# Graph layer with neighbour search: 160 instead of 144 blocks of the second product beside the scores, three quarters of each pair split by GpSimd

## What was changed

Forty steps instead of 36 are done beside the scores, so 160 blocks (80 chains) instead of 144, and 96 remain for the tail. In each of these chains GpSimd splits three half blocks, the second half of the first block and both halves of the second, instead of two. The units are done in a fixed order of turns, in which split and f32 units alternate; the first block is given back after the sixth unit (before: the fourth), the second after the eighth. `ahigh` keeps its two halves, now used round robin. The low part of the scaled rows is a new tile of full group size, the scaled rows are split two scans later than they are scaled, and the last two sums of neighbours in the tail are done one by one at the end instead of in the loop.

```diff
-HEAD_STEPS = 36
+HEAD_STEPS = 40
...
+    TURNS = [(0, 2), (0, 3), (0, 0), (1, 0), (1, 1), (0, 1), (1, 2), (1, 3)]
+    CHAIN = len(TURNS)
+    HALF_AT = (0, 3, 6)
+    HALVES = [(0, 1), (1, 0), (1, 1)]
...
-            def block_parts(n):
-
-                c = n // BPG
-                slot, landed, count = a_slot(n)
-                pool.wait_ge(landed, count)
-                for half in range(2):
-                    cols = slice(half * HW, (half + 1) * HW)
-                    if c and half == 0:
-                        pool.wait_ge(ahalf_used, c)
-                    if c and half == 1:
-                        pool.wait_ge(prod_ready, c + IBS)
-                    pool.tensor_copy(ahigh[:, cols], slot[:, cols]).then_inc(ahigh_ready, 1)
-                    pool.wait_ge(ahigh_ready, 2 * c + half + 1)
-                    pool.tensor_tensor(ring_low[:, n % R2, cols], slot[:, cols], ahigh[:, cols].bitcast(F32),
-                                       ALU.subtract).then_inc(alow_ready, 1)
+            def half_of_block(chain, h):
+
+                b, part = HALVES[h]
+                n, at = chain * BPG + b, len(HALVES) * chain + h
                 slot, landed, count = a_slot(n)
+                cols = slice(part * HW, (part + 1) * HW)
+                high = ahigh[:, at % 2 * HW:(at % 2 + 1) * HW]
                 pool.wait_ge(landed, count)
+                if at >= 2:
+                    was_chain, was = divmod(at - 2, len(HALVES))
+                    if was < 2:
+                        pool.wait_ge(ahalf_used, 2 * was_chain + was + 1)
+                    else:
+                        pool.wait_ge(prod_ready, was_chain + 1 + IBS)
+                pool.tensor_copy(high, slot[:, cols]).then_inc(ahigh_ready, 1)
+                pool.wait_ge(ahigh_ready, at + 1)
+                pool.tensor_tensor(ring_low[:, n % R2, cols], slot[:, cols], high.bitcast(F32),
+                                   ALU.subtract).then_inc(alow_ready, 1)
...
                             scaled_rows(p)
+                        if p * GT < HEAD_STEPS and e == max(group_ends[p] + 6, given_back) + 2:
                             row_parts(p)
...
-                for n in range(HEAD):
-                    if in_parts(n) and e == scan_of_unit(n * TPB) - LEAD:
-                        block_parts(n)
+                for chain in range(HEAD // BPG):
+                    for h, u in enumerate(HALF_AT):
+                        if e == scan_of_unit(chain * CHAIN + u) - LEAD:
+                            half_of_block(chain, h)
...
+                bank, acols = pp[:, par, c, :], slice(jt * BLK, (jt + 1) * BLK)
+                if beside and k >= 2:
+                    h = HALVES.index((b, jt // 2))
+                    at = len(HALVES) * chain + h
+                    if u == HALF_AT[h]:
+                        pe.wait_ge(alow_ready, at + 1)
+                    yh, yl = yhigh[:, g % 2, k, :], ycur_low[:, g % 2, k, :]
+                    ah = ahigh[:, at % 2 * HW + jt % 2 * BLK:at % 2 * HW + (jt % 2 + 1) * BLK]
+                    pe.matmul(bank, yh, ah, start=(u == 0), stop=False)
+                    pe.matmul(bank, yl, ah, start=False, stop=False)
+                    mm = pe.matmul(bank, yh, ring_low[:, n % R2, acols], start=False, stop=(u == CHAIN - 1))
+                    if u == HALF_AT[h] + 1 and h < 2:
                         mm.then_inc(ahalf_used, 1)
                 else:
+                    if beside or jt == 0:
+                        pe.wait_ge(landed, count)
+                    mm = pe.matmul(bank, ycur[:, g % 2, k, :], a[:, acols], start=(u == 0), stop=(u == CHAIN - 1))
+                if u == CHAIN - 1:
+                    mm.then_inc(prod_ready, 1)
+                elif u == (5 if beside else TPB - 1):
+                    mm.then_inc(block_used, 1)
...
-                if summed < 2 * GT:
+                if summed < 2 * GT - 2:
                     sum_neighbours(summed, summed % 2)
                     summed += 1
...
-            assert summed == 2 * GT
+            assert summed == 2 * GT - 2
+            sum_neighbours(2 * GT - 2, 0)
             norm(GT - 1)
             complete(GT - 1, 1, 1)
+            sum_neighbours(2 * GT - 1, 1)
             norm(GT)
```

More of the change, by code:

```diff
@@ L124, in scan_of_unit @@
         return next(e for e in range(FIRST_SCAN, SCANS) if units_by(2 * e + 1) > unit)
-    def in_parts(n):
-        return n < HEAD and n % BPG == BPG - 1
+    TURNS = [(0, 2), (0, 3), (0, 0), (1, 0), (1, 1), (0, 1), (1, 2), (1, 3)]
+    CHAIN = len(TURNS)
+    HALF_AT = (0, 3, 6)
+    HALVES = [(0, 1), (1, 0), (1, 1)]
+    assert BPG == 2 and TPB == 4 and HEAD_STEPS % GT == 0
+    assert all(TURNS[u:u + 2] == [(b, 2 * h), (b, 2 * h + 1)] for u, (b, h) in zip(HALF_AT, HALVES))
     table_at = {}
@@ L204, in gnn_resnorm @@
         ahigh = sb("ahigh", [P, QW], F32R)
-        yhigh = sb("yhigh", [P, 2, TPB, D], F32R)
-        ylow = sb("ylow", [P, 2, TPB, D], F32R)
+        yhigh = sb("yhigh", [P, 2, GT, D], F32R)
         w1 = sb("w1", [P, D])
@@ L352, in gnn_resnorm @@
         cand_f = w1[:, :].rearrange("p (t k) -> p t k", k=NC)
-        ycur = s3("ycur", [P, 2, GT, D])
+        lent = ExitStack()
+        ycur = maker(lent)("ycur", [P, 2, GT, D])
+        lent.close()
+        ycur_low = s3("ycur_low", [P, 2, GT, D], F32R)
         xw_g = s3("xw_g", [P, GT * D])
@@ L394, in a_slot @@
             use, k = divmod(n - HEAD, SLOTS_TAIL)
-            return a_tail[:, k - R2, :] if k >= R2 else ring2[:, k, :], tail_loaded[k], 16 * (use + 1)
-        assert HEAD % R2 == 0
+            slot = a_tail[:, k - R2, :] if k >= R2 else ring2[:, (HEAD + k) % R2, :]
+            return slot, tail_loaded[k], 16 * (use + 1)
         CONSTS = 8
@@ L587, in row_parts @@
                 pool.wait_ge(ycur_ready, p + 1)
-                late = ycur[:, p % 2, TPB:, :]
-                pool.tensor_copy(yhigh[:, p % 2], late).then_inc(yparts, 1)
+                late = ycur[:, p % 2, 2:, :]
+                high = yhigh[:, p % 2, 2:, :]
+                pool.tensor_copy(high, late).then_inc(yparts, 1)
                 pool.wait_ge(yparts, 2 * p + 1)
-                pool.tensor_tensor(ylow[:, p % 2], late, yhigh[:, p % 2].bitcast(F32), ALU.subtract).then_inc(yparts, 1)
-            def block_parts(n):
-                c = n // BPG
+                pool.tensor_tensor(ycur_low[:, p % 2, 2:, :], late, high.bitcast(F32), ALU.subtract).then_inc(yparts, 1)
+            def half_of_block(chain, h):
+                b, part = HALVES[h]
+                n, at = chain * BPG + b, len(HALVES) * chain + h
                 slot, landed, count = a_slot(n)
+                cols = slice(part * HW, (part + 1) * HW)
+                high = ahigh[:, at % 2 * HW:(at % 2 + 1) * HW]
                 pool.wait_ge(landed, count)
-                for half in range(2):
-                    cols = slice(half * HW, (half + 1) * HW)
-                    if c and half == 0:
-                        pool.wait_ge(ahalf_used, c)
-                    if c and half == 1:
-                        pool.wait_ge(prod_ready, c + IBS)
-                    pool.tensor_copy(ahigh[:, cols], slot[:, cols]).then_inc(ahigh_ready, 1)
-                    pool.wait_ge(ahigh_ready, 2 * c + half + 1)
-                    pool.tensor_tensor(ring_low[:, n % R2, cols], slot[:, cols], ahigh[:, cols].bitcast(F32),
-                                       ALU.subtract).then_inc(alow_ready, 1)
+                if at >= 2:
[8 more added lines that the diff above has]
+                                   ALU.subtract).then_inc(alow_ready, 1)
             LEAD = 3
@@ L900, in _, with a_unit @@
             pe.sem_inc(block_used, IBS)
[L902 to L907, removed]
+            def a_unit(chain, u):
+                s, c = divmod(chain, IBS)
+                par, g = s % 2, s // GT
+                beside = s < HEAD_STEPS
+                b, jt = TURNS[u] if beside else divmod(u, TPB)
+                n, k = chain * BPG + b, b * TPB + jt
+                if u == 0:
                     if s >= (NG - 1) * GT + 2:
@@ L911, in a_unit @@
                         pe.wait_ge(prod_free, s * IBS + c + 1)
-                if n % (GT * STEP_BLOCKS) == 0 and jt == 0:
+                if chain % (GT * IBS) == 0 and u == 0:
                     if g < NG - 2:
@@ L916, in a_unit @@
                         pe.wait_ge(ycur_tail, g - (NG - 2) + 1)
+                    if beside:
+                        pe.wait_ge(yparts, 2 * (g + 1))
                 a, landed, count = a_slot(n)
[L918 to L932, removed]
+                bank, acols = pp[:, par, c, :], slice(jt * BLK, (jt + 1) * BLK)
@@ L940, in a_block @@
+                if u == CHAIN - 1:
+                    mm.then_inc(prod_ready, 1)
+                elif u == (5 if beside else TPB - 1):
+                    mm.then_inc(block_used, 1)
             def a_block(n):
                 for jt in range(TPB):
-                    a_unit(n, jt)
```

(7 more changed lines are left out.)

## The program it belongs to

```python
def _lap_mul(A, x):
    d = 1.0 / jnp.sqrt(jnp.sum(A, axis=-1))
    return d[:, None] * (A @ (d[:, None] * x))
z = leaky_relu(_lap_mul(A, x) @ W1 + b1, 0.1)
sq = jnp.sum(z * z, axis=-1)
d2 = jnp.maximum(sq[:, None] + sq[None, :] - 2.0 * (z @ z.T), 0.0)
S = jnp.exp(-jnp.sqrt(d2 + 1e-10) / 2.0)
S = where(rank of S in its row < 4, S, 0.0)
out = _lap_mul(S + A, x) @ W2 + b2
return layernorm(x + out)
```

## The kernel as it stood

| | before |
|---|---|
| time, median of 3 | 2785.4 us |
| profiled execution: time, span | 2787.49 us, 2785.7 us |
| whole span, busy: TensorE, VectorE, ScalarE, GpSimd | 91%, 76%, 41%, 39% |
| 1500 to 1750 us (beside the scores), busy: TensorE, VectorE, ScalarE, GpSimd | 244.8, 242.6, 200.3, 128.7 us of 250 |
| 2370 to 2500 us (tail), busy: TensorE, VectorE, GpSimd; DMA rate | 130.0, 41.1, 91.5 us of 130; 388 GB/s |
| 2500 to 2650 us (tail), busy: TensorE; DMA rate | 150.0 us of 150; 389 GB/s |
| granted TensorE clock, 1500 to 2650 us | 1.00 |
| scans (MAX8) from 1500 to 2250 us | 144 |

### Its profile

How to read it: one execution, slowest core, us unless ns; L and a number is a source line. 1 busy time by engine, 2 the same in 40 slices (tenths; PEclk the granted TensorE clock), 3 DMA queues, 4 the chain that set the end, 5 groups by cost and what they waited for, 6 DMA issues and landing times.

```text
span 2785.7 us, 23966 instructions
## 1 busy us (share of the span) xinstructions
PE 2542.5 (91%) x8174; PEld 1514.2 (54%) x8174; DVE 2107.3 (76%) x2265; ACT 1142.5 (41%) x1262; POOL 1077.5 (39%) x867
## 2 busy tenths in 40 slices
PE   0457889999999999996899999999999999999988
PEld 0123434444445766654677676776767677444444
DVE  5888877756534877558999999999999999233356
ACT  0000000000002665447877888787887877000000
POOL 0000000000002678800555555554554554677760
PEclk9779999999999999999999999999999999999999
DMA  9999988777646455541344454444444445999983
GB/s 366 395 390 413 395 341 326 315 294 310 247 175 226 153 192 187 209 178 57 106 166 166 143 173 146 166 159 144 159 159 164 145 160 186 387 391 389 388 317 129
DMA packets 116983, 662.43 MB, mean 238 GB/s; under 512 B 14208, under 2 KB 31104, under 8 KB 41344
## 3 DMA queue, kind: packets, MB, share of 16 engines
q1 hardware_dynamic: 95776, 627.28, 59.2%
q0 software_dynamic: 10496, 25.18, 2.7%
q10 hardware_dynamic: 10592, 8.46, 0.9%
HBM read 652.48 MB, written 8.39 MB: 237 GB/s over the span
## 4 chain that ended last, share of the span: by engine, by line
PE 45%; issue 35%; POOL 9%; DVE 7%; ACT 3%; DMA 0%; DVEq 0%; POOLq 0%; ACTq 0%
PE pp L935 9%; POOL rows L645 8%; PE gb L849 7%; PE gb L851 7%; PE gb L850 7%; PE pp L877 6%; DVE cand L1134 3%; DVE cand_at L1146 2%; PE pp L930 2%; PE pp L931 2%; PE pp L929 2%; ACT y L708 1%; PE pp L873 1%; PE pp L874 1%; PE pp L875 1%
## 5 line engine op out<-in xcount | busy, mean ns | idle before, releaser
L1014 DVE TENSOR_TENSOR acc<-acc,ring 128x2048 f32<-128x2048 f32 x202 | 463.0, 2292 | 153.8 <-DMA ring<-adjb 151.7
L708 ACT ACTIVATE y<-gb 128x1024 f32<-128x1024 f32 x448 | 458.3, 1023 | 265.1 <-PE gb L851 232.8
L1134 DVE MAX8 cand<-y 128x8 f32<-128x2048 f32 x224 | 511.1, 2282 | 71.3 <-ACT y L708 70.7
L700 ACT ACTIVATE gb<-sqb 128x1024 f32<-128x1024 f32 x512 | 526.8, 1029 | 16.5 <-PE gb L891 0.3
L849 PE MATMUL gb<-zTh 128*128 128x512 f32 x1024 | 489.8, 478 | 34.7 <-ACT gb L700 34.7
L1146 DVE FIND_INDEX8 cand_at<-cand,y 128x8 uint32<-128x2048 f32 x224 | 511.6, 2284 | 0.3 <-issue 0.3
L935 PE MATMUL pp<-ring,ycur 128*128 128x512 f32 x912 | 430.4, 593 | 0.3 <-issue 0.3
L851 PE MATMUL gb<-zTh,zTl 128*128 128x512 f32 x1024 | 405.4, 396 | 0.0
L850 PE MATMUL gb<-zTl,zTh 128*128 128x512 f32 x1024 | 404.0, 395 | 0.0
L807 PE MATMUL gb<-ring,y 128*128 128x512 f32 x704 | 328.3, 622 | 51.4 <-ACT d_all L665 27.4
L606 POOL TENSOR_TENSOR ring_low<-ring,ahigh 128x1024 fp32r<-128x1024 f32 x144 | 344.7, 2393 | 11.6
(11 more groups left out here) (132 smaller groups left out, 2498.3 us busy)
## 6 DMA issues: line engine op xcount, KB each, us to landing
ring<-adjb SPq DMA_DIRECT2D x494, 1024.0 KB, 6.2
a_tail<-adjb SPq DMA_DIRECT2D x70, 1024.0 KB, 12.5
aggT<-adjb SPq DMA_DIRECT2D x26, 1024.0 KB, 12.5
xw_g<-xT POOLq DMA_DIRECT2D x8, 512.0 KB, 4.3
ycur<-x SPq DMA_DIRECT2D x8, 512.0 KB, 6.2
yw_table<-xw_g POOLq DMA_DIRECT2D x8, 512.0 KB, 4.1
rows<-yw_table,nb_all POOLq DMA_INDIRECT x256, 5.7
out<-y_out ACTq DMA_DIRECT2D x7, 512.0 KB, 5.7
```

The costliest lines, as they stand in the source:

```text
L700: act.activation(gb[:, 2 * h:2 * h + 2, :].rearrange("p a b -> p (a b)"), sqb[:, cols], ACT.Copy).then_inc(seeded, 1)
L708: act.activation(keys_of(e)[:, h * HW:(h + 1) * HW], gb[:, 2 * h:2 * h + 2, :].rearrange("p a b -> p (a b)"), ACT.Copy).then_inc(half_read ...
L1014: dve.tensor_tensor(acc[:], slots1[before] if k == 1 else acc[:], slots1[slot], ALU.add).then_inc(rows_added, 1)
L1134: dve.max(best, keys_of(e)).then_inc(knn_step, 1)
```

## On the chip

New time over old: 1.0091, so slower.

The changed kernel takes 2813.5 us (median of four, 2810.0 to 2814.5) against 2785.8 us of the kernel before in the same comparison: ratio 1.0091, 95% interval 1.0079 to 1.0103. It is slower by 28 us; 2791 us, 6 us slower, had been predicted. The median lies 1.5 us over the upper end of the range, 2812 us; the ratio on the 2785.4 us of before gives 2811 us.

A forecast was written before the change was run, and what follows sets the result against it. TensorE was taken as the bound beside the scores, GpSimd's gathers in the tail. Tail -43, score stage +24, slot waits +24 and GpSimd +10 made about +15 us, rounded down to +6: 2791 us, range 2761 to 2812 us.

The forecast's parts named there:

- this circle: Beside the scores: slot give-back, landing, cast and subtraction take about 12.6 us against 12.8 us per chain; waits cost 24 us.
- TensorE's extra work: Score stage: 72 chains get some 24 us cheaper, eight more bring 47 us; it ends about 24 us later.
- TensorE as the floor: Beside the scores TensorE is the bound: f32r matmuls every 0.23 us, f32 passes every 0.43 us.
- The tail: After the scores: 16 fewer blocks save 55 us of TensorE, but only 43 us of the 412 us can go.
- the gathers as the floor: In the tail GpSimd's 256 gathers take 342 us from the scores' end, so it can't go under about 368 us.
- what lies behind the last gather: At the tail's end: landing, a sum of 16 products and the last norm, together some 25 us.
- GpSimd's own work: Beside the scores GpSimd, busy 10.3 of 12.8 us, also does row weights, scaled rows and row parts: perhaps 10 us more.
- Rounding down: Whole kernel: the sum of about +15 us was lowered to +6 us since either wait may be smaller.

The follow-up runs named there:

- 36 steps: Changed kernel with 36 steps beside the scores as before, keeping the new order of units and third split half: 2814.8 us, ratio 1.0087.

## Review

### Why the prediction had the side right and the size too small

**The main cause.** The changed kernel is 28 us slower because TensorE waits for blocks that come too late into one of only three slots. With a fourth slot, and for its room half of the half-squares that seed the scores, the kernel took 2775.4 us instead of 2813.5 us, 38 us less and 0.45% under the kernel before (ratio 0.9955, interval 0.9938 to 0.9972). That room can hold at most about 7 us of it: the same room taken with three slots, and spent on two more buffers for the high part, gave 7 us. The circle is: the first block of a chain is given back after the sixth unit, the next load lands in 4.8 us, GpSimd casts and subtracts for 3.4 us, and only then may the next chain's fourth unit begin. The prediction named this circle, put it at 12.6 us beside a chain of 12.8 us, and priced it at 24 us, a microsecond in three chains of ten. (Its terms, 4 + 4.8 + 1.04 + 2.39 us, add up to 12.2 us; that is also the shortest distance between two fourth units in the trace of the changed kernel.) This price came true: the waits before that unit measured 26.9 us, in 24 of 80 chains. The term was mis-sized because it had nothing for what such a wait drags along. With the fourth slot the gathers began 36 us earlier: 27 us are these waits, 4 us waits before the other halves, some 2 us the lower clock (3.4 us less at 1.2 GHz), and some 3 us were not told apart. So the lack of a slot cost 31 to 38 us and not 24.

**TensorE's extra work: right.** The forecast was that 80 chains of 5.9 us in place of 72 of 6.2 us put off the end of the scores by 24 us. Without the slot waits the stretch between scans 64 and 250 is 1006 us against 974 us before, and counted matmuls explain some 22 us of these 32 (543 more f32r ones of 0.23 us, 242 fewer f32 passes of 0.43 us). TensorE as the floor was tested: leaving 27 us of VectorE's small operations out of the kernel before gave 4 us, leaving 31 us out of the kernel with four slots gave 8 us in that stretch and nothing in the time.

**What was missing there: VectorE's floor lies just below.** In the kernel before VectorE is almost full as well: between scans 64 and 250 it is idle for 30 of 974 us. When the new order is kept but the 16 blocks are put back into the tail, TensorE has 24 us less to do beside the scores than before, yet the kernel took 2814.8 us. VectorE was idle for 33 of 996 us there, so just as full. With 38.5 us of small VectorE operations left out of that kernel it took 2797.2 us. So the cheaper chain bought nothing by itself: right below TensorE's floor comes VectorE's, and it had risen by 19 us, because operations of 0.4 us lasted up to 2.6 us when they began under a GpSimd operation. The Trainium skill, "SBUF — State Buffer", section "Who interferes with whom", says that a VectorE instruction with two SBUF inputs contends with a GpSimd instruction that reads SBUF, and calls the port pair that they share an exclusive lock; the trace agrees (one such operation took 1448 instead of 747 ns in the mean, and each long one ended 0.3 us after the GpSimd operation that it began under). GpSimd's load alone did not cost time: the kernel before with a spare cast and subtraction per chain ran at ratio 1.0004, with 4 us of such excess more. Even with those operations left out, the stretch is some 24 us longer than TensorE's smaller work asks for, and no run takes this apart: 17 us at 1.2 GHz cost some 9 us, waits for split halves some 7 us, and the rest is open.

**The tail: right kind, too small.** The forecast was 43 us back, with the gathers as the floor; it was 50.7 us (403.4 to 352.7 us from the first gather to the end). The gathers did take 332 us again and end the kernel: the last one starts 21 us before the end. The 342 us for the gathers and the idle time before them came true (9.0 us before the first one, 331.5 us from its start to the start of the last, and 1 us for that one), though they do not run from the end of the scores: the last score search ends at 2441.1 us, 19 us before the first gather, as before (18 us). The mis-sized part is what lies behind the last gather, put at 25 us and measured at 20 us (2792.5 to 2812.7 us), and the rest went by rounding (412 - 367 is 45 us, written as 43). TensorE's last block ends at 2789.9 us, about with the gathers, so 50.7 of its 55 us could be kept.

**GpSimd's own work: a term of 10 us that came at the start alone.** The forecast put 10 us on GpSimd, busy 10.3 of 12.8 us, being late because its row weights and scaled rows fall into its splitting. With a fourth slot the waits for split halves after the first one are some 1.5 us over the whole stage, so beside the scores this cost next to nothing. The price fell due before the first chain. Before, the first unit was an f32 one that needs no GpSimd; now it is a split one, and GpSimd comes to it only after the weights and scaled rows of the first group. It begins 7.6 us later, and the granted clock from 1300 to 1400 us falls from 0.98 to 0.93: from 1340.7 us, while TensorE is idle (1337.0 to 1343.6 us), to 1347.5 us it is 1.2 GHz, and from 1385.0 us again for 3.4 us. With the first chain two scans later the kernel took 2803.7 us, 7 us less by the ratios. The Trainium skill, "TensorE: Matmul & The Clock Gate", section "What's actually happening", tells of the same two levels, with the half rate after idleness; the trace agrees.

**Rounding down.** The terms of the forecast (-43 + 24 + 24 + 10) made +15 us, and it went to +6 us on the ground that a wait may be smaller. Nothing in the profile said so. The other errors partly cancelled: waits, clock and start took 54 us where the forecast had 24 + 10, and the tail gave back 8 us more than forecast. With the measured terms the sum is -50.7 + 23.6 + 7.6 + 32.3 + 14.2 = +27.0 us. Here the 14.2 us are what was left over and not a measurement of their own. Waits behind a nearly closed circle were better rounded up.

### What to carry to other kernels

When work is moved beside a full engine, close every circle of slot, load, preparation and use on paper, with each buffer's give-back point in it, and compare the longest circle with the period: where the two are about equal, as here (12.2 to 12.6 beside 12.8 us), expect waits, and a cost beyond the waits themselves. A fourth slot cured it here. An earlier give-back or faster preparation would shorten the same circle; neither was run. And before making the bounding engine's work cheaper, read how full the next one is: here 24 us less on TensorE alone gave nothing, with VectorE as full as before.

### What the runs showed of the hardware

- VectorE operations with two SBUF inputs, and casts of 128 x 32, that begin under a GpSimd cast or subtraction of 128 x 1024 last until it ends: 0.4 us alone, up to 2.6 us so. In four traces (before, changed, 36 steps, four slots) 62 of 63 such operations on `pick` did. MAX8 and FIND_INDEX8 of 128 x 2048 are untouched (2280 and 2284 ns before, 2284 and 2284 ns with GpSimd half as busy again), and so is the add into `aggT` with one input in PSUM (at most 0.69 us in all four).
- TensorE's clock falls to 1.2 GHz with idle spells: in the changed kernel from 1340.7 to 1347.5 us, around an idle spell of 6.6 us (granted clock 0.93 instead of 0.98 from 1300 to 1400 us); in the kernel with 36 steps seven times from 1541 to 2240 us, during or within 1.5 us after idle spells of 2.0 to 4.4 us (0.98 instead of 1.00). While it is low, f32r matmuls start every 0.43 us.
- At 2.4 GHz f32r matmuls start every 0.23 us and f32 passes every 0.43 us: split in three, a unit of 512 columns costs 0.70 us in place of 0.86 us.
